# A hybrid network of four layers on one core: indirect scatters and gathers held to two, four and two transfers under way

## The chip, the cores and the metric

The kernel runs on one core of one Trainium2 chip. The metric is the time of one execution on the device in microseconds (us). Engines are written as the profile writes them: PE is TensorE, DVE is VectorE, ACT is ScalarE, POOL is GpSimd and SP is SyncE. POOL issues the indirect transfers, which are gathers and scatters of whole rows by a list of row numbers. SP issues nearly all the plain ones.

## The reference, cut to what matters

Four layers are applied in turn to x of 4 x 1024 tokens by 256 floats: a recurrent time mix, a mixture of experts, a retention layer, and the same mixture of experts again with the same weights.

```python
x = x + attn_a(layernorm(x))     # time mix
x = x + ffn(layernorm(x))        # "moe1"
x = x + attn_b(layernorm(x))     # retention
x = x + ffn(layernorm(x))        # "moe2"

def ffn(x):                       # n = 4096 tokens, E = 64 experts, K = 4 choices a token
    logits = flat @ router_w
    _, topk_idx = top_k(logits + router_bias, K)
    topk_scores = normalised softmax scores of the K choices
    g = silu(flat @ wg[e]); u = flat @ wu[e]
    routed = sum over the K choices of score * (g * u) @ wd[e]
    shared = sum over 2 shared experts, every token
    return routed + shared
```

## The kernel before

The tokens stand in SBUF as 32 tiles of 128 tokens. A call of `experts` runs one mixture of experts in three stages, and it is called twice.

**Route.** Eight blocks of four tiles. For each block DVE and PE choose four experts for each token and compute a slot, that is a row of a DRAM buffer in which tokens of one expert lie together (`slots_of`). POOL then scatters the normalised tokens into these rows: 16 scatters a block, one for each tile and choice, each of 128 rows of 1 KB, so 128 scatters in a layer (`route_gpsimd`, line 855). PE, ACT and DVE meanwhile run shared experts. SP loads the weights `w_gu` (8 MB) when the stage starts. After each block's scatters have landed it loads a piece of `w_d` into the place where the block's tokens were, and near the stage's end it loads the larger pieces (line 638).

**Experts.** 96 pairs of tiles of 128 slots. SP loads a pair once all scatters have landed (line 1067), PE multiplies, and DVE copies the result into one of four buffers (`keep_y`, line 1264). In the first layer SP stores it. In the second POOL scatters it straight to the token's place, two scatters for each pair, so 192 in all (`experts_gpsimd`, line 1193). `keep_y` waits until the buffer that it takes has been read out, four pairs back.

**Sum.** In the second layer SP loads the four results of each token. In the first POOL gathers them, four gathers for a tile (`Choices.gather`, line 457): 32 gathers for the first eight tiles in `sum_gpsimd`, and the other 96 while the retention layer runs. DVE adds each with its weight (line 485). The gathers in the retention layer already wait, each until the one two before it has landed (`apart=True`). Those of `sum_gpsimd` do not.

POOL takes its instructions in the order of the program. A scatter waits for its block's slots, but for no earlier scatter. SP too takes its loads in order.

Of the kernel before, what the change touches and what calls it, by code (L numbers as in the profile page):

```python
# [435 lines left out]
class Choices:  # L436
# [8 lines left out]
        if t - self.first >= self.G:  # L445
            engine.wait_ge(self.sem("added"), 2 * self.K * ((t - self.first - self.G) // 2 + 1))

    def gather(self, pool, t, apart=False):

        self.free(pool, t)  # L450
        for i in range(self.K):
            before = self.K * (t - self.first) + i - 2
            if apart and before >= 0:
                turn, place = divmod(before // self.K, self.G)
                pool.wait_ge(self.sem(f"in{(self.first + place) % self.G}_{i % 2}"),
                             16 * (self.K // 2 * turn + before % self.K // 2 + 1))
            pool.indirect_dma_start(out=self.ring[:, t % self.G, i, :], in_=self.k.slots.y, out_offset=None,  # L457
                                    in_offset=bass.IndirectOffsetOnAxis(ap=self.k.slot[:, t, i:i + 1], axis=0))\
                .then_inc(self.sem(f"in{t % self.G}_{i % 2}"), 16)
# [33 lines left out]
def experts(nc, k, phase, turn, scatters, early, sum_tiles, router_w, router_bias, w_gu, w_d, sw_gu, sw_d, out=None):  # L493
# [5 lines left out]
    K = 4  # L499
    KH = D // P  # L500
    BLK = 4
    N = BLK * P
    NB = NT // BLK
# [93 lines left out]
        late_sht = arena.take(LATE_HRING, N)  # L597
        assert arena.at <= E * D + 2 * KH * E * F
    AHEAD = 3
    LANDED = 16 * BLK * K  # L600
    WD_LOADS = NB + 2
    assert 1 <= FB < NB - AHEAD + 2

# [2 lines left out]
    with ExitStack() as ctx:  # L606
# [21 lines left out]
        def route_sync(sp):  # L628
            sp.dma_start(rw, router_w.rearrange("(h p) n -> p h n", p=P)).then_inc(sem("rw"), 16)
            for j in range(BLK):  # L630
                sp.dma_start(bias[:, j, :], router_bias.rearrange("(o e) -> o e", o=1).to_broadcast([P, E]))\
                    .then_inc(sem("rw"), 16)
            sp.dma_start(sgu, sw_gu.rearrange("(h p) n -> p h n", p=P)).then_inc(sem("shared_w"), 16)
            sp.dma_start(sd, sw_d.rearrange("(j p) n -> p j n", p=P)).then_inc(sem("shared_w"), 16)
            sp.dma_start(wgu, w_gu.rearrange("(h p) e n -> p h e n", p=P)).then_inc(sem("wgu"), 16)

            def load_down(first, end):
                sp.dma_start(wd[0:F, first:end], w_d[first:end].rearrange("e f d -> f e d")).then_inc(k.wd_in, 16)

            assert XN_END % D == 0 and SGU_END % D == 0  # L640
            for n in range(NB):
                if n == NB - 2:
                    sp.wait_ge(sem("tile_expert"), 1)
                    sp.dma_start(slots.expert.rearrange("(p j) -> p j", j=2), tile_expert_i[0:NX // 2])\
                        .then_inc(sem("expert_out"), 16)
                    sp.wait_ge(sem("expert_out"), 16)
                    sp.dma_start(expert_row[0:1], slots.expert.rearrange("(o n) -> o n", o=1)).then_inc(sem("expert_in"), 16)
                if n == NB - 1:
                    sp.wait_ge(sem("gu_full"), SH * FB)
                    load_down(XN_END // D, SGU_END // D)  # L650
                    sp.wait_ge(sem("picks_done"), NB)
                    load_down(SGU_END // D, E)
                if n < NB - 1:
                    sp.wait_ge(sem(f"landed{n}"), LANDED)
                    load_down(BLK * n * W // D, BLK * (n + 1) * W // D)
            sp.wait_ge(sem("expert_in"), 16)
            sp.wait_ge(sem("wgu"), 16)
            hand_over(sp, "slots")
# [169 lines left out]
        def route_gpsimd(pool):  # L828
            pool.iota(tile_no[0:NX // 2], [[P, 2]], base=0, channel_multiplier=2 * P,
                      allow_small_or_imprecise_dtypes=True).then_inc(sem("tables"), 1)  # L830
            powers = Chain(pool, sem("power_steps"))

            def power(first, end):
                pool.wait_ge(sem("var_ready"), end)
                powers.link(pool.tensor_tensor(rstd[:, first:end], rstd[:, first:end],
                                               k.minus_half[:, 0:BLK * (end - first)].rearrange("p (n j) -> p n j", j=BLK),
                                               ALU.pow))
                pool.tensor_tensor(offset[:, first:end], offset[:, first:end], rstd[:, first:end], ALU.mult)\
                    .then_inc(sem("moments_ready"), end - first)

            if scatters:
                pool.iota(xn[:, :, D + K:D + 2 * K], [[K * P, NT], [1, K]], base=-slots.NOWHERE, channel_multiplier=K,
                          allow_small_or_imprecise_dtypes=True).then_inc(sem("tables"), 1)
            power(0, 1)
            power(1, 2)
            power(2, 5)
            pool.wait_ge(k.slots_zeroed, 16 * k.ZEROINGS * (1 + scatters))
            pool.wait_ge(sem("tables"), 2 if scatters else 1)
            for n in range(NB):
                pool.wait_ge(sem("xn_done"), BLK * (n + 1))  # L850
                pool.wait_ge(sem("slots_ready"), n + 1)
                for j in range(BLK):
                    t = BLK * n + j
                    for i in range(K):
                        pool.indirect_dma_start(out=x_slots, in_=xn[:, t, :], in_offset=None,  # L855
                                                out_offset=bass.IndirectOffsetOnAxis(ap=slot[:, t, i:i + 1], axis=0))\
                            .then_inc(sem(f"landed{n}"), 16)
                if n == 1:
                    power(5, 8)
            pool.wait_ge(sem("moments_ready"), NB)  # L860
            hand_over(pool, "slots")
# [199 lines left out]
        def experts_sync(sp):  # L1061
# [8 lines left out]
                sp.wait_ge(exp_sem("y_kept"), n + 1)  # L1070
                sp.dma_start(y_v[n], ytile[:, n % YRING]).then_inc(exp_sem(f"y_out{n % YRING}"), 16)

            sp.wait_ge(sem(f"landed{NB - 1}"), LANDED)
            load(0)
            load(1)
            if scatters:
# [109 lines left out]
        def experts_gpsimd(pool):  # L1186
            if scatters:
                for n in range(NP):
                    if n % 2 == 0:
                        pool.wait_ge(exp_sem("targets"), n // 2 + 1)  # L1190
                    pool.wait_ge(exp_sem("y_kept"), n + 1)
                    for j in range(2):
                        pool.indirect_dma_start(  # L1193
                            out=slots.y_of, in_=ytile[:, n % YRING, j, :], in_offset=None, bounds_check=slots.pairs - 1,
                            oob_is_err=False, out_offset=bass.IndirectOffsetOnAxis(
                                ap=goes_to[:, 2 * n + j:2 * n + j + 1], axis=0))\
                            .then_inc(exp_sem(f"y_out{n % YRING}"), 16)
# [214 lines left out]
        def sum_gpsimd(pool):  # L1412
            if not scatters:
                for place in range(YRING):
                    pool.wait_ge(exp_sem(f"y_out{place}"), Y_LANDED * NP // YRING)
                for t in range(sum_tiles):
                    choices.gather(pool, t)

        def sum_vector(dve):
            def multiply(q):  # L1420
# [79 lines left out]
def retention(nc, k, w_qk, w_vg, w_o, b_q, b_k, b_vg, b_o, gn_w, gn_b, gamma, batches, zeroes):  # L1500
# [74 lines left out]
    with ExitStack() as ctx:  # L1575
# [325 lines left out]
        def _(pool):  # L1901
# [54 lines left out]
            layernorm_power(1)  # L1956
            def gather(b, tiles):
                for t in tiles:
                    choices.gather(pool, TB * b + t, apart=True)

            gather(1, [0, 1])
            pool.wait_ge(sem("decay"), 16 * 4 * CH)
# [329 lines left out]
```

## Time and profile before

| what | value |
|---|---|
| median of 3 runs | 1583.02 us (1582.27 to 1587.88) |
| profiled execution, its own time | 1583.98 us |
| its span, first to last instruction | 1582.3 us |
| busy: PE, DVE, POOL, ACT | 81%, 70%, 59%, 43% |
| mean granted clock of TensorE | 0.909 |

The span is 1.7 us shorter than the execution's own time. Busy shares are averages over stages which differ, so they do not say what a stage waits for; the rows further down are read stage by stage. In rows, q0 is the queue of POOL's indirect transfers and q1 that of SP's.

### The profile page before, as it was taken

The numbers are of one execution on the slowest core, as the hardware profiler recorded it, in microseconds if no ns is written. First come the engines' busy times: TensorE is split into PE (matmuls) and PEld (weight loads), VectorE is DVE, ScalarE is ACT, GpSimd is POOL, SyncE is SP. The second block draws the span as 40 slices with busy tenths as digits, with TensorE's granted clock in tenths as the row PEclk, the third lists the DMA queues.
The fourth block names the chain that finished last, engine by engine and source line by source line (L and its number), as shares of the span: only waits on it lengthen the run. The fifth ranks groups of instructions, "written<-read, shape, count | busy, mean of one in ns | idle before, by whom it ended". The sixth has DMA issues, their size and how long they took to land. (4 is left out here: it accounts for less than half of the span.)

```text
span 1582.3 us, 24645 instructions
## 1 busy us (share of the span) xinstructions
PE 1280.1 (81%) x7400; PEld 870.5 (55%) x7400; DVE 1108.0 (70%) x2768; ACT 687.8 (43%) x1463; POOL 937.0 (59%) x1064
## 2 busy tenths in 40 slices
PE   6588566998799997786679899765999688888784
PEld 2244343665688883444446565642665566666542
DVE  4899887776366663437548683678777388888868
ACT  4999421221466662141233433321222377677520
POOL 2999647777555555355575713027777377777710
PEclk9799867999999998896979999867999799999987
DMA  9900072323788874253533511063332766664187
GB/s 359 411 1 0 2 292 101 108 102 110 235 276 274 276 257 149 67 151 102 218 104 105 220 42 81 2 253 120 110 107 102 207 201 195 211 193 154 45 305 266
DMA packets 116747, 257.63 MB, mean 163 GB/s; under 512 B 22759, under 2 KB 44686, under 8 KB 116116
## 3 DMA queue, kind: packets, MB, share of 16 engines
q1 hardware_dynamic: 88436, 188.51, 34.6%
q0 software_dynamic: 27648, 67.70, 12.6%
q8 instruction: 53, 0.87, 0.2%
q14 instruction: 66, 0.54, 0.1%
q10 hardware_dynamic: 544, 0.00, 0.0%
HBM read 124.76 MB, written 139.75 MB: 167 GB/s over the span
## 5 line engine op out<-in xcount | busy, mean ns | idle before, releaser
L855 POOL DMA_INDIRECT slots_x<-arena,slot x256 | 272.3, 1064 | 105.5 <-issue 74.1
L1193 POOL DMA_INDIRECT pairs_y<-arena x192 | 188.5, 982 | 79.2 <-issue 44.9
L1112 PE MATMUL moe_narrow<-arena 128*128 128x128 f32 x1536 | 208.4, 279 | 30.9 <-DVE arena L1256 30.1
L1112 PEld LDWEIGHTS moe_narrow<-arena 128*128 128x128 f32 x1536 | 187.7, 193 | 42.7 <-issue 41.3
L700 PE MATMUL moe_wide<-arena 128*128 128x512 f32 x384 | 187.4, 635 | 17.8 <-DVE arena L966 17.8
L457 POOL DMA_INDIRECT arena<-slots_y,slot x128 | 134.4, 1050 | 99.5 <-DMA arena<-slots_y,slot 64.8
L1256 DVE TENSOR_TENSOR arena<-arena,moe_narrow 64x128 f32<-64x128 f32 x384 | 111.6, 291 | 95.7 <-ACT arena L1160 88.3
L485 DVE SCALAR_TENSOR_TENSOR residual<-arena,gate,residual 128x256 f32<-128x256 f32 x256 | 119.6, 536 | 61.7 <-DMA arena<-slots_y,slot 46.9
L1154 ACT ACTIVATE arena<-moe_narrow 128x512 f32<-128x512 f32 x192 | 114.6, 597 | 102.8 <-PE moe_narrow L1112 55.7
L1101 PE MATMUL moe_narrow<-ident,arena 128*128 128x128 f32 x768 | 125.7, 288 | 16.6 <-DMA arena<-slots_x 16.5
L1264 DVE COPY arena<-moe_wide 128x512 f32<-128x512 f32 x192 | 128.2, 688 | 7.3 <-DMA pairs_y<-arena 2.7
L700 PEld LDWEIGHTS moe_wide<-arena 128*128 128x128 f32 x384 | 76.6, 206 | 98.1 <-issue 97.0
L1170 ACT ACTIVATE arena<-arena 64x256 f32 x288 | 118.5, 411 | 25.9 <-issue 10.4
L785 ACT ACTIVATE arena<-moe_wide 128x512 f32<-128x512 f32 x48 | 28.7, 597 | 221.6 <-PE moe_wide L700 221.6
L1125 PE MATMUL moe_wide<-arena 64*128 64x256 f32 x768 | 122.1, 415 | 2.6 <-DVE arena L1264 1.5
L1101 PEld LDWEIGHTS moe_narrow<-ident,arena 128*128 128x128 f32 x768 | 85.5, 144 | 63.3 <-issue 61.8
L1056 POOL COPY arena<-arena 128x256 f32 x192 | 70.7, 398 | 80.0 <-PE moe_narrow L1112 68.1
L711 PE MATMUL moe_narrow<-arena 128*128 128x256 f32 x384 | 93.1, 396 | 14.4 <-DVE arena L966 12.7
L1686 PE MATMUL ret_pj<-arena 128*128 128x512 f32 x192 | 94.3, 634 | 10.1 <-ACTq L1822 5.6
L711 PEld LDWEIGHTS moe_narrow<-arena 128*128 128x128 f32 x384 | 74.0, 198 | 27.2 <-DVE arena L966 14.3
L2038 DVE TENSOR_TENSOR arena<-ret_sc,arena 128x512 f32<-128x512 f32 x128 | 79.4, 682 | 12.3 <-PE ret_sc L1733 8.3
L1160 ACT ACTIVATE arena<-moe_narrow 64x256 f32<-64x256 f32 x192 | 72.0, 375 | 18.1 <-PE moe_narrow L1112 14.1
(259 smaller groups left out, 2398.8 us busy)
## 6 DMA issues: line engine op xcount, KB each, us to landing
slots_x<-arena SPq DMA_DIRECT2D x48, 528.0 KB, 5.2
arena<-slots_x SPq DMA_DIRECT2D x96, 264.0 KB, 3.3
slots_x<-arena SPq DMA_DIRECT2D x48, 512.0 KB, 15.1
arena<-slots_x SPq DMA_DIRECT2D x96, 256.0 KB, 3.7
slots_y<-arena SPq DMA_DIRECT2D x96, 256.0 KB, 3.3
arena<-w_gu SPq DMA_DIRECT2D x2, 8192.0 KB, 31.0
arena<-pairs_y SPq DMA_DIRECT2D x32, 512.0 KB, 5.1
residual<-x SPq DMA_DIRECT2D x8, 512.0 KB, 8.8
```

What stands on the lines that cost most here:

```text
L457: pool.indirect_dma_start(out=self.ring[:, t % self.G, i, :], in_=self.k.slots.y, out_offset=None, in_offset=bass.IndirectOffsetOnAxis(ap= ...
L485: dve.scalar_tensor_tensor(tile, self.ring[:, place + j, i, :], weight, tile, ALU.mult, ALU.add)\
L700: last = pe.matmul(bank[:, :], sgu[:, h, at:at + P], xnt[n % TRING][:, h, :], start=h == 0, stop=h == KH - 1)
L711: last = pe.matmul(down_ps[:, i, :], sht[:, (SH * n + m) % HRING, at:at + P], sd[:, m, :], start=m == 0, stop=m == SH - 1)
L855: pool.indirect_dma_start(out=x_slots, in_=xn[:, t, :], in_offset=None, out_offset=bass.IndirectOffsetOnAxis(ap=slot[:, t, i:i + 1], axis=0))\
L1101: last = pe.transpose(xt_ps[n % 2][:, (j * KH + h) * P:(j * KH + h + 1) * P], xin[:, n % XRING, j, h * P:(h + 1) * P], k.ident[:, :])
L1112: last = pe.matmul(h_ps[n % 2][:, j * P:(j + 1) * P], weights[:, n % 3, j, h, :], xt[:, n % XTRING, (j * KH + h) * P:(j * KH + h + 1) * P] ...
L1125: last = pe.matmul(y_ps[n % 2][:, j, 0:D], ht[rows, n % HTRING, j * P:(j + 1) * P], wd_pair[rows, n % HTRING, :], start=True, stop=True)
L1154: act.activation(xt[:, n % XTRING], xt_ps[n % 2][:, :], ACT.Copy).then_inc(exp_sem("xt_read"), 1)
L1170: act.activation(wd_pair[j * F:(j + 1) * F, n % HTRING, :], down_of(held[n][j]), ACT.Copy)\
L1193: pool.indirect_dma_start(out=slots.y_of, in_=ytile[:, n % YRING, j, :], in_offset=None, bounds_check=slots.pairs - 1, oob_is_err=False, o ...
L1264: dve.tensor_copy(ytile[:, n % YRING], y_ps[n % 2][:, :, 0:D]).then_inc(exp_sem("y_kept"), 1)
```

## The change

Three places get a limit on the transfers that POOL may have under way.

```diff
-    def gather(self, pool, t, apart=False):
+    def gather(self, pool, t, under_way):
...
-            before = self.K * (t - self.first) + i - 2
-            if apart and before >= 0:
+            before = self.K * (t - self.first) + i - under_way
+            if before >= 0:
...
-    LANDED = 16 * BLK * K
+    UNDER_WAY = 2
+    LANDED = 16 * BLK * K // UNDER_WAY
...
                 if n < NB - 1:
-                    sp.wait_ge(sem(f"landed{n}"), LANDED)
+                    for nth in range(UNDER_WAY):
+                        sp.wait_ge(sem(f"landed{nth}"), LANDED * (n + 1))
                     load_down(BLK * n * W // D, BLK * (n + 1) * W // D)
...
                     for i in range(K):
+                        nth = K * t + i
+                        if nth >= UNDER_WAY:
+                            pool.wait_ge(sem(f"landed{nth % UNDER_WAY}"), 16 * (nth // UNDER_WAY))
                         pool.indirect_dma_start(out=x_slots, in_=xn[:, t, :], in_offset=None,
                                                 out_offset=bass.IndirectOffsetOnAxis(ap=slot[:, t, i:i + 1], axis=0))\
-                            .then_inc(sem(f"landed{n}"), 16)
+                            .then_inc(sem(f"landed{nth % UNDER_WAY}"), 16)
...
-            sp.wait_ge(sem(f"landed{NB - 1}"), LANDED)
+            for nth in range(UNDER_WAY):
+                sp.wait_ge(sem(f"landed{nth}"), LANDED * NB)
...
                     pool.wait_ge(exp_sem("y_kept"), n + 1)
+                    if n >= 2:
+                        pool.wait_ge(exp_sem(f"y_out{(n - 2) % YRING}"), Y_LANDED * ((n - 2) // YRING + 1))
...
-                    choices.gather(pool, t)
+                    choices.gather(pool, t, 2)
...
-                    choices.gather(pool, TB * b + t, apart=True)
+                    choices.gather(pool, TB * b + t, 2)
```

No transfer is added, removed or moved past another. What changes is what POOL waits for. In the listings below a semaphore stands under the name that its number had first in the program.

On POOL, at the start of the first layer's route, before the change: the first two blocks.

```order
L855 DMA slots_x<-arena,slot 24576x256 [waits mix_op_full,moe1_slots_ready,moe1_tables,slots_zeroed]
L855 DMA slots_x<-arena,slot 24576x256 x15
L855 DMA slots_x<-arena,slot 24576x256 [waits moe1_slots_ready,mix_op_full]
L855 DMA slots_x<-arena,slot 24576x256 x15
L835 TENSOR_TENSOR arena<-arena,minus_half 128x12 [waits moe1_var_ready]
```

The same place with the change (`mix_x4` and `mix_x5` are the semaphores of the even and the odd scatters).

```order
L860 DMA slots_x<-arena,slot 24576x256 [waits mix_sums_ready,moe1_slots_ready,moe1_tables,slots_zeroed]
L860 DMA slots_x<-arena,slot 24576x256
L860 DMA slots_x<-arena,slot 24576x256 [waits mix_x4]
L860 DMA slots_x<-arena,slot 24576x256 [waits mix_x5]
L860 DMA slots_x<-arena,slot 24576x256 [waits mix_x4]
```

Each scatter from the third on now carries a wait of its own.

On POOL, in the second layer's experts, before the change: the scatters of the pairs 1 to 3, two for each pair.

```order
L1193 DMA pairs_y<-arena 16384x256 [waits moe1_tables]
L1193 DMA pairs_y<-arena 16384x256
L1193 DMA pairs_y<-arena 16384x256 [waits moe1_tables,mix_v_free]
L1193 DMA pairs_y<-arena 16384x256
L1193 DMA pairs_y<-arena 16384x256 [waits moe1_tables]
```

The same place with the change (`mix_sums_ready` and `mix_inverse` are the landings from the first and the second of the four buffers).

```order
L1201 DMA pairs_y<-arena 16384x256 [waits moe1_tables]
L1201 DMA pairs_y<-arena 16384x256
L1201 DMA pairs_y<-arena 16384x256 [waits mix_sums_ready,moe1_tables,mix_exp2]
L1201 DMA pairs_y<-arena 16384x256
L1201 DMA pairs_y<-arena 16384x256 [waits mix_inverse,moe1_tables]
```

From pair 2 on, the first scatter of a pair also waits for both scatters of the pair two before.

## Rows read from the trace of the kernel before

**Rows 1.** The page's parts 1 and 3: engines' busy time; queue, packets, MB, share.

```profile
PE 1280.1 (81%) x7400; PEld 870.5 (55%) x7400; DVE 1108.0 (70%) x2768; ACT 687.8 (43%) x1463; POOL 937.0 (59%) x1064
...
q0 software_dynamic: 27648, 67.70, 12.6%
```

**Rows 2.** The chain that ended last: start us, us, what.

```profile
1241.43 3.74 DMA slots_x<-arena,slot
...
1509.12 2.87 DMA pairs_y<-arena
```

**Rows 3.** Timeline, second layer's route: start, us, what, [idle before <-releaser].

```profile
1062.47 1.08 POOL L855 DMA_INDIRECT slots_x<-arena,slot  x1 [11.28 <-DVEq L945]
...
1130.46 0.96 POOL L855 DMA_INDIRECT slots_x<-arena,slot  x1 [0.31 <-issue]
...
1146.59 1.74 POOL L855 DMA_INDIRECT slots_x<-arena,slot  x1 [0.30 <-issue]
...
1198.15 0.96 POOL L855 DMA_INDIRECT slots_x<-arena,slot  x1 [0.89 <-DVEq L945]
...
1221.96 0.96 POOL L855 DMA_INDIRECT slots_x<-arena,slot  x1 [2.16 <-DVEq L945]
```

**Rows 4.** The scatters' line 855 alone: time from issue to landing.

```profile
DMA to landing us min/median/max: 2.4/2.4/4.3
```

**Rows 5.** DVE's timeline beside the long scatter of 1146.59.

```profile
1146.28 1.22 DVE L936 TENSOR_TENSOR arena<-arena 128x1024 f32<-128x1024 bf16 x1
```

**Rows 6.** Timeline of POOL's gathers in the retention layer, which wait already.

```profile
733.38 0.94 POOL L457 DMA_INDIRECT arena<-slots_y,slot  x1 [0.85 <-DMA arena<-slots_y,slot]
...
736.40 0.94 POOL L457 DMA_INDIRECT arena<-slots_y,slot  x1 [0.83 <-DMA arena<-slots_y,slot]
...
832.83 0.95 POOL L457 DMA_INDIRECT arena<-slots_y,slot  x1 [0.80 <-DMA arena<-slots_y,slot]
...
836.39 0.96 POOL L457 DMA_INDIRECT arena<-slots_y,slot  x1 [1.25 <-DMA arena<-slots_y,slot]
```

**Rows 7.** Line 457 alone, gathers of 829 to 862 us: issue to landing.

```profile
DMA to landing us min/median/max: 2.7/2.8/2.8
```

**Rows 8.** Timeline of the first layer's sum, all engines.

```profile
604.34 1.01 POOL L457 DMA_INDIRECT arena<-slots_y,slot  x1 [10.40 <-DMA slots_y<-arena]
...
644.80 0.94 POOL L457 DMA_INDIRECT arena<-slots_y,slot  x1 [0.30 <-issue]
...
647.64 2.86 DVE L485 SCALAR_TENSOR_TENSOR residual<-arena,gate,residual 128x256 f32<-128x256 f32 x7 [1.73 <-DMA arena<-slots_y,slot]
...
651.24 1.19 PE L1341 MATMUL moe_narrow<-arena 128*128 128x256 f32 x2 [3.63 <-DVE residual L1436]
```

**Rows 9.** Line 457, 604 to 650 us: who waited for it (us, times).

```profile
  DVE residual L485: 25.5, 6
```

**Rows 10.** DMA queues from 1062.5 to 1066.4 us, and what was issued.

```profile
q1 hardware_dynamic: 47, 1.54, 91.7%
...
slots_x<-arena,slot POOLq DMA_INDIRECT x4
```

**Rows 11.** DMA queues from 1066.4 to 1069 us.

```profile
q0 software_dynamic: 77, 0.25, 24.7%
```

**Rows 12.** DMA queues from 1233.5 to 1238.9 us, and what was issued.

```profile
q0 software_dynamic: 37, 0.11, 7.2%
...
slots_x<-arena,slot POOLq DMA_INDIRECT x6
```

**Rows 13.** SP's timeline near the end of the second route.

```profile
1229.99 2.03 SPq L638 DMA_DIRECT2D arena<-w_d  x3
```

**Rows 14.** DMA issues over the span: KB each, median us to landing.

```profile
arena<-w_d SPq DMA_DIRECT2D x1, 1536.0 KB, 13.2
```

**Rows 15.** Timeline of the second layer's experts: POOL's scatters and SP's loads.

```profile
1355.41 0.98 POOL L1193 DMA_INDIRECT pairs_y<-arena  x1 [0.30 <-issue]
1356.69 0.98 POOL L1193 DMA_INDIRECT pairs_y<-arena  x1 [0.30 <-DVE arena L1264]
...
1355.23 11.10 SPq L1067 DMA_DIRECT2D arena<-slots_x  x6
```

**Rows 16.** DMA queues from 1356.3 to 1358.2 us.

```profile
q0 software_dynamic: 4, 0.02, 2.1%
```

**Rows 17.** DMA queues from 1358.2 to 1359.9 us.

```profile
q0 software_dynamic: 129, 0.38, 58.7%
```

**Rows 18.** Line 1193 alone: what ended POOL's idle time (us, times).

```profile
  issue: 44.9, 147
```

## The prediction

> **What bounds the kernel now.** The page comes first. No engine is busy throughout: PE has 81%, POOL 59% [rows 1]. So the question is which stage ends with a transfer of POOL's, and I read those stages one by one.
>
> The chain of waits shows two such places. The second route ends with the last scatter and 3.74 us until it has landed; only then does SP load the first expert tiles. The second layer's experts end with the last scatter of y and 2.87 us [rows 2]. The first route has the same code, the same counts and the same pattern of rows, so I price it like the second. Third, the timeline of the first sum shows DVE waiting for gathers: 25.5 us in six waits, the last one until 647.64, and behind it PE until 651.24 [rows 8, 9].
>
> Inside a route POOL is not the pace. Its scatters start 1.26 us apart (0.96 busy and 0.30 of idle time), a little more when one is long. From 1130.46 to 1198.15 three blocks take 67.7 us, 22.6 each. Before the last two blocks it waits for slots, 0.89 and 2.16 us [rows 3]. So DVE and PE pace the blocks, and POOL has about 3 us in hand before the last one. In the y stage it is the other way round: a scatter of 0.98 us starts every 1.28 us, and 147 of the 192 follow on their predecessor with nothing else to wait for [rows 15, 18]. There POOL is the pace.
>
> **The price of one wait.** The trace has a model of the new wait, the gathers in the retention layer. Their landing takes 2.8 us [rows 7]. Gather and second-next gather start 3.02 us apart, 733.38 and 736.40 [rows 6]: landing plus about 0.25 us. Where another wait stands ahead of it, as before the first gather of a tile, it is 3.56 us, 832.83 to 836.39: landing plus 0.76.
>
> A scatter lands after 2.4 us [rows 4]. Held to two, scatter and second-next are 2.65 us apart, against 2.52 now. That is 0.13 for two, if nothing else is on the queues. A scatter that lands later by some time now passes that time on to POOL; until now it passed on nothing.
>
> The Trainium skill, "DMA: Bandwidth & Descriptors", section "Anatomy of one DMA — SWDGE (gpsimd) path", fits 2.0 us and the bytes over 436 GB/s to one transfer. For 128 KB that makes 2.3 us, an estimate: two under way would then allow one each 1.15 us, and the limit would never be felt. The trace's landing is longer.
>
> **Term 1, the first sum: +6 us.** 32 gathers start from 604.34 to 644.80, 1.25 to 1.3 apart [rows 8]. With two under way a pair takes 3.02 us, and the last would start at 604.34 + 15 x 3.02 + 1.25 = 650.9, 6.1 later. DVE and PE stand behind it, and PE's last matmuls of the stage follow at once. The bounds are 4 us (DVE finds something to do while it waits) and 7.5 us (each of eight tiles costs a little more). I take 6.
>
> **Term 2, the two routes: +19 us.** In each there are three parts.
>
> (a) *The start.* The first scatter is issued at 1062.47 while `w_gu` is being loaded. From 1062.5 to 1066.4 four scatters are issued and not one packet of their queue moves [rows 10]. Then to 1069 there are 77 [rows 11]. A transfer is 48 packets: 27648 [rows 1] over 576 transfers (128 scatters in each route, 128 gathers, 192 scatters of y), so the first has landed near 1069. Now the third scatter starts at 1065; then it waits until about 1069. This is 4 us late, in both routes.
>
> (b) *The run.* 7 blocks of 16 scatters at 0.065 each is 7 us. The 3 us in hand go off. Something more is hidden: a scatter is long when DVE runs a long operation as it starts, as 1146.59, 1.74 us beside line 936 [rows 3, 5], and a POOL that waits anyway loses less by that. If all were hidden, the last block would start 4 − 3 = 1 us late, and if nothing 4 + 7 − 3 = 8. I take 4.5, in the middle. Against it, each route has six more loads of `w_d` during the run which can hold a transfer to the longest landing, 4.3 us [rows 4]: at 1.9 us each this adds up to 11 us. I keep that for the range.
>
> The rule to the long scatters is in the Trainium skill, "SBUF — State Buffer", section "SBUF: two separate sides": DVE and GpSimd share a port pair that one of them holds for a whole instruction, and descriptors can't be written meanwhile. The trace agrees: the scatter of 1146.59 ends 0.83 us after the operation that was running.
>
> (c) *The end.* The large pieces of `w_d` are issued at 1229.99 [rows 13], and one of 1.5 MB takes 13.2 us [rows 14]. From 1233.5 to 1238.9 POOL issues six scatters and only 37 packets of its queue move, not one transfer [rows 12]. Now these scatters pile up and land soon after each other when the load lets up, the last 3.74 us after its issue. With two under way POOL issues nothing for about 8 us, and six or seven scatters remain to be issued at 1.33 each: last landing near 1240 + 8 + 2.4 = 1250.4, against 1245.2. That is 5 us, bounds 2 (more get through) and 7. SP's load waits for block 6, so it can't slip ahead of the last block.
>
> A route is later by 4.5 + 5 = 9.5, the two by 19. Bounds from the parts: 2 x 3 = 6 and 2 x (8 + 7 + 8) = 46. What follows waits for the landing, and so shifts with it.
>
> **Term 3, the y stage: +8 us.** The new wait lets a pair's first scatter start when the second of the pair two before has landed. Natural spacing of these two is 3 x 1.284 = 3.85 us. The wait stands on instructions ahead of the scatter, so I use landing + 0.76. At 2.4 us of landing it needs 3.16 and costs nothing. But SP's loads of tiles go out beside it: with a scatter issued at 1355.41 only 4 packets move from 1356.3 to 1358.2, and 129 from there to 1359.9 [rows 15 to 17]. So both scatters of that pair land near 1359.9, the second 3.2 us after its issue: 3.96, which is 0.1 too long. Every second pair meets such a load. 47 of them at 0 to 0.5 us give bounds of 0 and 24. I take 0.17 each, near the row, 8 us.
>
> **The retention layer: 0.** Its gathers have the same wait before and after [rows 6]. SP's waits are on the same transfers, split in two semaphores.
>
> **Sum.** 6 + 19 + 8 = 33. The profiled execution took 1583.98, so 1617.0. The median before, 1583.02, is 1 us below it, which is less than the rounding of my terms.
>
> **The rivals.**
>
> *The limit is hardly felt* (A): POOL's run hides the waits, y costs nothing, and only the starts, the ends and the sum remain: 6 + 2 x (1 + 4) + 0 = 16, so 1600. For it speaks the slack of 3 us and that 3.16 is below 3.85; against it that a wait passes on each late landing.
>
> *POOL becomes the pace of the route* (B): each further load's delay adds, so that waiting adds to every block, not only to the first and the last, and most of the bound of y comes in: 6 + 2 x 15 + 16 = 52, so 1636. It decides from a mean landing of about 2.7 us instead of 2.4: a pair then takes 2.95 and 16 scatters 23.6, a whole us more than the 22.6 that a block has now [rows 3]. The maximum of 4.3 speaks for it [rows 4].
>
> *Not slower* (C): landings fall when fewer transfers share the queues. Place: the route. Price: if a scatter with one companion lands in under 2.27 us, two under way keep the pace of 1.26 and only starts and ends count, and these would be paid back by quicker loads: 1584, no change. Against it: the minimum of the landings is 2.4 already, and gathers with two under way still need 2.7 at least [rows 7]. The Trainium skill's page named above, in the same section, would give this result with its 2.3 us.
>
> *The long scatters come from a full queue* (D), and vanish with the limit. The last block has one, 0.5 us, and before it DVE paces; so even then a route gains under 1 us and the rest of the sum stays. It changes no number.
>
> **How the numbers follow.** About 0.5%, 8 us, is what a measurement of this kernel can tell from no change. Chances: the forecast 0.57 (1606 to 1628), A 0.20, B 0.15, C 0.08. From them: faster 0.02 (a part of C), same 0.06, slower 0.92. The range takes in most of A and half of B: 1597 to 1643.
>
> **What would show it.** The scatters of a route should start about 1.33 us apart and wait for a DMA, not for "issue"; the third should start 6 us after the first. The gathers of the sum should stand 3.02 apart in twos, with PE's last matmuls of that stage 6 us later after its start. Last scatter to first scatter of a route: now 179 us, then 188. The y stage, from first to last scatter: now about 192 x 1.284 = 246.5 us [rows 15], then 254. I am wrong if scatters still start 1.26 apart, if the route's end is set by another engine, or if the y stage waits at every pair.

## The result and the profile after

The changed kernel takes 1687.3 us (median of 10 runs), the kernel before 1583.46 us beside it. The ratio is 1.0656 (95% interval 1.0632 to 1.0681). That is 104 us slower. The prediction was 1617 us with a range up to 1643, so the direction was right and the size three times too small. The profiled execution took 1693.4 us, with a span of 1691.7.

What each stage takes can be read from the first and the last start of its indirect transfers. Here are the rows of the four stages of the kernel before, each from the view of one line (count, ns of one, first and last start).

```profile
L855 POOL DMA_INDIRECT slots_x<-arena,slot x128: 954/960/1915, 222.1 to 401.6; - x128
L855 POOL DMA_INDIRECT slots_x<-arena,slot x128: 956/960/2017, 1062.5 to 1241.4; - x128
L457 POOL DMA_INDIRECT arena<-slots_y,slot x32: 942/946/1276, 604.3 to 644.8; - x32
L1193 POOL DMA_INDIRECT pairs_y<-arena x192: 978/980/1055, 1262.6 to 1509.1; - x192
```

The same four with the change:

```profile
L860 POOL DMA_INDIRECT slots_x<-arena,slot x128: 954/959/1912, 220.8 to 427.8; - x128
L860 POOL DMA_INDIRECT slots_x<-arena,slot x128: 954/960/1846, 1093.8 to 1299.9; - x128
L457 POOL DMA_INDIRECT arena<-slots_y,slot x32: 940/945/1249, 629.9 to 678.4; - x32
L1201 POOL DMA_INDIRECT pairs_y<-arena x192: 977/980/1083, 1320.7 to 1616.7; - x192
```

| stage, first to last start (us) | before | after | longer by | predicted |
|---|---|---|---|---|
| first route | 179.5 | 207.0 | 27.5 | 9.5 |
| second route | 178.9 | 206.1 | 27.2 | 9.5 |
| first sum | 40.5 | 48.5 | 8.0 | 6 |
| y | 246.5 | 296.0 | 49.5 | 8 |

These add up to 112 us. The profiled execution became 109.4 longer (1693.4 less 1583.98). The rest of the span, outside the four stages, went from 936.9 to 934.1 us. These 2.8 us are about what the routes get back at their ends: SP's first load behind a route goes out 1.6 and 1.3 us sooner after the route's last scatter. So the loss lies in the four stages, and not in a lower granted clock outside of them (its mean is 0.888 instead of 0.909).

**The routes.** POOL's timeline shows the start, the run and the end of the second route (start, us, what, and in brackets the idle time before).

```profile
1093.77 1.08 POOL L860 DMA_INDIRECT slots_x<-arena,slot  x1 [11.08 <-DVEq L950]
1095.16 0.96 POOL L860 DMA_INDIRECT slots_x<-arena,slot  x1 [0.30 <-issue]
1102.04 0.96 POOL L860 DMA_INDIRECT slots_x<-arena,slot  x1 [5.92 <-DMA slots_x<-arena,slot]
...
1122.93 0.96 POOL L860 DMA_INDIRECT slots_x<-arena,slot  x1 [0.83 <-DMA slots_x<-arena,slot]
...
1172.45 0.96 POOL L860 DMA_INDIRECT slots_x<-arena,slot  x1 [0.97 <-DMA slots_x<-arena,slot]
...
1245.27 0.96 POOL L860 DMA_INDIRECT slots_x<-arena,slot  x1 [0.82 <-DMA slots_x<-arena,slot]
...
1271.37 0.96 POOL L860 DMA_INDIRECT slots_x<-arena,slot  x1 [0.97 <-DMA slots_x<-arena,slot]
...
1275.81 0.96 POOL L860 DMA_INDIRECT slots_x<-arena,slot  x1 [0.30 <-issue]
1283.77 0.96 POOL L860 DMA_INDIRECT slots_x<-arena,slot  x1 [7.00 <-DMA slots_x<-arena,slot]
```

The third scatter waits 5.92 us. Block 1 starts at 1122.93, 29.2 us after the first scatter. Before it was 21.8, by this row and the first of [rows 3]:

```profile
1084.24 0.96 POOL L855 DMA_INDIRECT slots_x<-arena,slot  x1 [0.30 <-issue]
```

Blocks 3 to 5 took 67.7 us [rows 3] and take 72.8 now (1172.45 to 1245.27). POOL no longer waits for slots before the last two blocks, so its small reserve is gone. In the last block, which starts at 1271.37, two scatters are in the queue and POOL stands for 7.00 us. The queues in that time, as against [rows 12]:

```profile
q1 hardware_dynamic: 1754, 1.78, 96.0%
q0 software_dynamic: 96, 0.27, 9.8%
```

From 1274.6 to 1283.5 us 1754 packets of SP's loads moved, and 96 of POOL's, which are exactly its two scatters. None of the 96 moved from 1276 to 1281 us, while SP's loads moved 1017. SP's last three loads of `w_d`, with the large pieces among them, start here (SP's timeline):

```profile
1271.93 1.95 SPq L639 DMA_DIRECT2D arena<-w_d  x3
```

That is 0.56 us after the block's first scatter; before the change it was 8.03 us after it (1229.99 less 1221.96, [rows 13, 3]). So 13 of the block's 16 scatters are still to be issued when the queue is free again, and not six or seven. Over the whole route POOL now waits for landings:

```profile
POOL slots_x L860 <- DMA slots_x<-arena,slot: 62.8, 96, 7.0
```

**The y stage.** The list of waits from 1320 to 1616 us (who waits for whom, us, times, the longest) seems to blame DVE (19.8 of the 80.8 us stand before the stage's first scatter, as 20.2 us did before the change):

```profile
POOL pairs_y L1201 <- DVE arena L1272: 80.8, 41, 19.8
...
DVE arena L1272 <- DMA pairs_y<-arena: 67.7, 42, 3.4
```

The chain of waits tells more. It hangs on landings all through (start, us, what):

```profile
1416.54 3.74 DMA pairs_y<-arena
1420.37 0.70 DVE arena L1272
1422.41 6.24 DMA pairs_y<-arena
1428.74 0.70 DVE arena L1272
1430.78 4.61 DMA pairs_y<-arena
```

Each such step is the second scatter of an even pair. 3.74 us after 1416.54 it has landed, at 1420.28; 2.13 us later, at 1422.41, the second scatter of the next even pair starts. That 2.13 is 0.85 until POOL's first scatter and 1.28 to its second. Two pairs thus take a landing and 2.13 us. At POOL's own pace they take 5.14 [rows 15: four times 1.284], so a landing may take 3.0 us. Here it takes 3.74 to 6.24. The timeline around one of them shows why (all engines; rows between them left out):

```profile
1428.74 0.69 DVE L1272 COPY arena<-moe_wide 128x512 f32<-128x512 f32 x1 [3.32 <-DMA pairs_y<-arena]
...
1429.50 0.98 POOL L1201 DMA_INDIRECT pairs_y<-arena  x1 [3.54 <-DVE arena L1272]
...
1430.55 0.17 DVE L1255 TENSOR_SCALAR arena<-arena 128x4 int32<-128x4 f32 x1
...
1430.78 0.98 POOL L1201 DMA_INDIRECT pairs_y<-arena  x1 [0.30 <-issue]
1430.85 13.80 SPq L1072 DMA_DIRECT2D arena<-slots_x  x6
```

The landing at 1428.65 releases DVE's copy and POOL's first scatter together. (The copy waits for its buffer, four pairs back; the scatter waits for the pair two back; at this point both are the same pair. So the DVE named as POOL's releaser was only last by a little.) DVE goes on to find the targets of two tiles and ends at 1430.72, and SP then issues the next two loads at 1430.85. POOL's second scatter starts at 1430.78. Before, the load went out 0.18 us before the *first* scatter of a pair [rows 15].

**The first sum** came out near the forecast: 8.0 us, a little over its bound of 7.5. DVE now waits 31.7 us for gathers, against 25.5 [rows 9], and PE's last matmuls start 54.9 us after the first gather, against 46.9 [rows 8].

```profile
681.14 2.86 DVE L485 SCALAR_TENSOR_TENSOR residual<-arena,gate,residual 128x256 f32<-128x256 f32 x7 [3.37 <-DMA arena<-slots_y,slot]
684.74 5.56 PE L1349 MATMUL moe_narrow<-arena 128*128 128x256 f32 x15 [5.27 <-DVE residual L1444]
```

### The profile page after: what moved, and what is told of

It reads as the page before. It is cut to its first block and busy times, and to the rows that moved or that the text cites. A ratio compares the mean times of both kernels' runs of the same rounds, so it can differ in the third digit from the quotient of the medians.

```text
span 1691.7 us, 24706 instructions
## 1 busy us (share of the span) xinstructions
PE 1296.4 (77%) x7400; PEld 882.7 (52%) x7400; DVE 1093.6 (65%) x2768; ACT 688.2 (41%) x1463; POOL 923.8 (55%) x1064
## 5 line engine op out<-in xcount | busy, mean ns | idle before, releaser
L860 POOL DMA_INDIRECT slots_x<-arena,slot x256 | 259.7, 1014 | 172.0 <-DMA slots_x<-arena,slot 125.6
L1201 POOL DMA_INDIRECT pairs_y<-arena x192 | 188.3, 981 | 128.4 <-DVE arena L1272 80.8
L1118 PE MATMUL moe_narrow<-arena 128*128 128x128 f32 x1536 | 216.2, 286 | 30.0 <-DVE arena L1264 29.1
L1118 PEld LDWEIGHTS moe_narrow<-arena 128*128 128x128 f32 x1536 | 195.5, 199 | 41.4 <-issue 39.8
L1107 PE MATMUL moe_narrow<-ident,arena 128*128 128x128 f32 x768 | 129.6, 295 | 70.0 <-DMA arena<-slots_x 69.3
L1272 DVE COPY arena<-moe_wide 128x512 f32<-128x512 f32 x192 | 128.2, 689 | 71.1 <-DMA pairs_y<-arena 67.7
L1131 PE MATMUL moe_wide<-arena 64*128 64x256 f32 x768 | 127.0, 428 | 36.0 <-DVE arena L1272 31.9
L787 ACT ACTIVATE arena<-moe_wide 128x512 f32<-128x512 f32 x48 | 28.7, 598 | 220.6 <-PE moe_wide L702 220.6
L1131 PEld LDWEIGHTS moe_wide<-arena 64*128 64x128 f32 x768 | 64.8, 191 | 58.5 <-issue 42.1
L713 PEld LDWEIGHTS moe_narrow<-arena 128*128 128x128 f32 x384 | 73.8, 197 | 27.3 <-DVE arena L971 14.4
```

Of the source, the lines that this page charges most:

```text
L713: last = pe.matmul(down_ps[:, i, :], sht[:, (SH * n + m) % HRING, at:at + P], sd[:, m, :], start=m == 0, stop=m == SH - 1)
L1107: last = pe.transpose(xt_ps[n % 2][:, (j * KH + h) * P:(j * KH + h + 1) * P], xin[:, n % XRING, j, h * P:(h + 1) * P], k.ident[:, :])
L1118: last = pe.matmul(h_ps[n % 2][:, j * P:(j + 1) * P], weights[:, n % 3, j, h, :], xt[:, n % XTRING, (j * KH + h) * P:(j * KH + h + 1) * P] ...
L1131: last = pe.matmul(y_ps[n % 2][:, j, 0:D], ht[rows, n % HTRING, j * P:(j + 1) * P], wd_pair[rows, n % HTRING, :], start=True, stop=True)
L1201: pool.indirect_dma_start(out=slots.y_of, in_=ytile[:, n % YRING, j, :], in_offset=None, bounds_check=slots.pairs - 1, oob_is_err=False, o ...
L1272: dve.tensor_copy(ytile[:, n % YRING], y_ps[n % 2][:, :, 0:D]).then_inc(exp_sem("y_kept"), 1)
```

## The experiments

The theory: a limited stage costs time where landings take longer than the room that the limit leaves, and long landings come from SP's loads; in the y stage these loads have been re-timed by the limit itself. The rivals are a fixed price for each wait, full buffers between DVE and POOL, and stages that disturb each other. All kernels below, unless it says otherwise, are the kernel before with the one edit.

### One place at a time

```diff
  routes_only: UNDER_WAY = 2 in the routes, nothing else
  y_only:   +  if n >= 2: pool.wait_ge(y_out of pair n - 2)
  sum_only: -  choices.gather(pool, t)
            +  choices.gather(pool, t, apart=True)
```

> Only the scatters of the two routes are limited to two under way; the first sum and y are as before. Theory (each limited stage pays for itself, since what follows waits for its last landing): first to last scatter of a route takes 206 to 207 us instead of 179 in both layers, +27 each, less about 1 us of the last landing, so +50 to +54 in all, near 1635; the sum (40.5 us) and the y stage (246.5 us) stay as before. Rival (the limits feed on each other: a route that ends late changes the clock and the phase of the later stages, and the y stage is long for that reason): the y stage is longer than 255 us here too, and the time is over 1645.

Measured: 1634.54 us against 1579.05 before, ratio 1.0358 (1.0323 to 1.0394). The routes take 205.9 and 206.6 us, the y stage 246.8.

> Only the scatters of y are limited to four under way; routes and sum as before. Theory: the y stage is long by itself, 290 to 298 us from first to last scatter instead of 246.5, so +46 to +51, near 1632. Rival (the y stage is only long behind the limited routes): under 255 us, at most +8, as the prediction had it.

Measured: 1621.78 us, ratio 1.0275 (1.0241 to 1.031). The y stage is long by itself, but at 283.7 us somewhat less than behind the limited routes, and less than the 290 to 298 that I expected:

```profile
L1195 POOL DMA_INDIRECT pairs_y<-arena x192: 977/980/1099, 1256.0 to 1539.7; - x192
```

> Only the 32 gathers of the first sum are limited to two under way. Theory: first to last gather 48 us instead of 40.5, and what follows is later by the same: +7 to +9, near 1591. Rival (the retention layer has slack and takes it back): 0 to +3.

Measured: 1591.35 us, ratio 1.0082 (1.005 to 1.0115). The three excesses are 55.5, 42.7 and 12.3 us, 110 together, against 104 for the whole. So within the intervals the stages pay one by one, and the retention layer gives nothing back.

### Which part of a route

```diff
+    HELD = (0,)              # block_first
+    HELD = range(1, NB - 1)  # blocks_between
+    HELD = (NB - 1,)         # block_last
...
+                        if n in HELD and nth >= 2:
+                            pool.wait_ge(sem(f"landed{n}_{i % 2}"), 16 * (nth // 2))
```

> In both routes only the 16 scatters of block 0 are held to two under way; blocks 1 to 7, the sum and y are free as before. Theory (three separate losses in a route): the wait for the third scatter, during which the load of w_gu holds the queue, and the waits behind it make block 1 start 7 us later than before; about 2.5 us of that are taken back where POOL used to wait before the last two blocks. First to last scatter 183 to 185 us instead of 179, +9 to +12 for the two routes. Rival (the start is a pile-up that clears by itself, and all of the 27 us a route comes from the later blocks): 179 to 180 us, time +0 to +2.

Measured: 1586.49 us against 1580.74, ratio 1.0034 (1.0014 to 1.0054). The routes take 181.6 and 184.4 us. The delay is there, but the free blocks behind it give more of it back than I reckoned.

> In both routes only blocks 1 to 6 are held to two under way; the first and the last block are free. Theory: each of these blocks takes 1 to 3 us more, 13 us a route in all, and 2.5 of it is covered by what POOL used to wait: first to last scatter 188 to 191 us, +20 to +24 for the two routes. Rival (the run is hidden, as the prediction had it, and the whole loss lies at the two ends): 179 to 182 us, time under +6.

Measured: 1594.24 us, ratio 1.0083 (1.0054 to 1.0111). The routes take 185.2 and 190.2 us. The run costs, but 13.5 us and not the 20 to 24 that I expected, and the first route falls short of the theory's number.

> In both routes only the last block of 16 scatters is held to two under way. Theory: POOL stands while the large loads of w_d hold the queue and has the rest of its scatters still to issue after that: the block takes 28.5 us instead of 19.5, last landing after 2.4 instead of 3.7 us: first to last scatter near 188, and +14 to +18 for the two routes. Rival (the scatters could not have landed earlier anyway, since the same load holds them in the queue too): +0 to +5.

Measured: 1602.09 us, ratio 1.0129 (1.0089 to 1.017). The routes take 191.3 and 189.4 us. The end alone costs most, 21.4 us, where I expected 14 to 18. The three excesses, 5.8, 13.5 and 21.4, add up to 41 us of 55. A likely reason, not shown by itself, is that each free stretch recovers something that the whole limit does not let it recover.

### The loads that hold the queue

The whole change, with the loads out of the way:

```diff
+            few = E // 2 if scatters else E
+            sp.dma_start(wgu[:, :, 0:few], ... [:, :, 0:few])
...
-                    load_down(XN_END // D, SGU_END // D)
-                    load_down(SGU_END // D, E)
...          (both issued behind the experts' first tiles instead)
```

> All of the change, with two loads out of the way: the two large pieces of w_d of each route (1.5 MB and 512 KB) are issued behind the first tiles of the experts, and in the second layer half of w_gu is not loaded at all, so that its load is over before the first scatter (the experts there compute with what stood in that place). Theory (the losses at the ends are the loads on the queue): the last block takes 21 to 23 us instead of 28.5 in both routes; block 0 takes 21 to 22 us in the second route, but still 27 in the first, whose load is whole; first to last scatter near 199 in the first and 194 in the second route. Rival (the loss is in the waits themselves, wherever they stand): 206 to 207 us in both, as in the whole change. The time itself tells little, since the experts get w_d later.

The kernel leaves out the second half of `w_gu` in the second layer, so only the lengths of its routes are read; one execution took 1691.58 us. Measured (routes of 199.0 and 196.5 us):

```profile
L860 POOL DMA_INDIRECT slots_x<-arena,slot x128: 954/960/2001, 221.2 to 420.2; - x128
L860 POOL DMA_INDIRECT slots_x<-arena,slot x128: 954/959/2001, 1101.7 to 1298.2; - x128
```

With the same waits, the routes are 8.0 and 9.6 us shorter. The last block takes 21.9 and 22.0 us instead of 28.7 and 28.5, so the end is the pieces of `w_d`. Block 0 of the second route, where half of `w_gu` is away, takes 23.8 us (1101.66 to 1125.44) instead of 29.2; in the first, whose load is whole, it takes 30.4, against 29.0 with the whole change. So the start is the load of `w_gu`. Blocks 1 to 6 stay long without these loads: 146.8 and 150.7 us, against 139.3 and 137.7 in the kernel before. Of the 19.5 us that the first route is still too long, 9.7 are in block 0 and 7.5 in these six blocks; of the 17.6 of the second, 13.0 are in the six.

> Only the routes are limited, to four under way instead of two. Theory (a scatter waits when the landing of the one that many places before takes longer than that many spacings): four spacings of 1.26 give 5.0 us less 0.25, so that ordinary landings of 2.4 us and those of 3 to 4 us beside small loads and long operations cost nothing. What stays are the two ends: the fifth scatter waits for the first, which lands after 6.5 us, +2; and at the large loads of w_d four instead of two scatters are in the queue, two spacings less than the 9 to 11 us of the run that held the last block alone, +6 to +9. First to last scatter 183 to 189 us instead of 206, time +10 to +20 over before. Rival (a price for each wait, whatever it waits for): 200 us or more, time over +40.

Measured: 1594.47 us against 1582.12, ratio 1.0067 (1.0044 to 1.0089), and 185.1 and 187.2 us a route:

```profile
L860 POOL DMA_INDIRECT slots_x<-arena,slot x128: 955/961/2012, 221.5 to 406.6; - x128
L860 POOL DMA_INDIRECT slots_x<-arena,slot x128: 955/961/1997, 1066.2 to 1253.4; - x128
```

There are about as many waits as with two, but most of them are met already. A large price for each wait, whatever it waits for, is excluded; what counts is the landing against the room.

### The y stage

Six under way instead of four: pair n waits for pair n - 3.

> Only the scatters of y are limited, to six under way instead of four: pair n waits for pair n-3. Theory (a loop from a scatter over its landing back to the next start, in which the landing of 4 to 6 us is what is too long): three pairs at 2.57 us give 7.7 us of room less 1.28 and 0.85, that is 5.6 us for a landing, and nearly all landings are shorter; y stage 246 to 252 us, the time +0 to +5. Rival (each wait costs POOL a fixed price, or the wait chains POOL to DVE): half of the 49 us or more stays, +25 and up.

Measured: 1580.43 us against 1579.05, ratio 1.001 (0.9992 to 1.0028): no change.

```profile
L1195 POOL DMA_INDIRECT pairs_y<-arena x192: 977/980/1056, 1258.9 to 1505.4; - x192
```

246.5 us, as before. One pair more of room hides nearly every landing.

```diff
  y_ring6 (on y_only):
-    XRING, XTRING, YRING, RING = (8, 2, 4, 8) if scatters else (5, 3, 4, 8)
+    XRING, XTRING, YRING, RING = (6, 2, 6, 8) if scatters else (5, 3, 4, 8)
```

> The limit on y alone, with six buffers for y instead of four (and six for the loaded tiles instead of eight, to make room). Nothing is left out. The list of waits says that POOL waits 80.8 us for DVE's copies of y, and DVE 67.7 us for landings. Theory (these names are of the event that came last; the loop is scatter, landing, next scatter, and buffers are not in it): the y stage stays at 275 to 298 us. Rival (the buffers are full, so that DVE holds up POOL): with two more of them the y stage falls under 262 us.

Measured: 1617.67 us against 1579.87, ratio 1.0237 (1.0205 to 1.0269).

```profile
L1195 POOL DMA_INDIRECT pairs_y<-arena x192: 977/980/1093, 1259.3 to 1542.4; - x192
```

283.1 us, as with four buffers. So the time that the list of waits puts down to DVE is not a lack of buffers. (The loaded tiles have two buffers fewer in this run; SP's loads still go out behind the second scatter, at 1337.77 after 1337.70.)

```diff
  y_tails (on y_only), for the tiles from the ninth pair on:
-                sp.dma_start(xin[:, n % XRING], x_v[n])
+                sp.dma_start(xin[:, n % XRING, :, D:], x_v[n][:, :, D:])
```

> The limit on y alone, and from the ninth pair on the loads of the second layer bring only the 8 last columns of a tile (which hold the targets); the 256 others are left out, so the experts there compute with old tokens. Theory (the loads are what holds the landings back): a landing is 2.4 us, two pairs need 4.5 of 5.14 us, y stage 246.5 to 249 us. Rival (the waits themselves, or POOL's chain with DVE, cost the time): still 275 us or more.

The kernel leaves out the 256 columns of values, so only the length of the stage is read; one execution took 1590.13 us. Measured:

```profile
L1198 POOL DMA_INDIRECT pairs_y<-arena x192: 977/980/1053, 1262.2 to 1515.3; - x192
```

253.1 us. Without the loads' bytes 31 of the 37 us are gone. Some 6.6 us stay, in a few pairs that wait about 1 us each; what delays those was not found.

```diff
  y_shift (on y_only):
                 for n in range(XRING, NP):
+                    sp.wait_ge(exp_sem("xt_full"), n - n % 2 - XRING + 4)
                     load(n)
```

> The limit on y alone, and the loads of tiles in the second layer go out later: each pair of loads also waits for PE's transposes of three more tiles of that ring, about 1.3 us after where they go now. Nothing is left out. Theory (phase: the landing that POOL waits for also lets DVE go on, DVE releases the two loads of tiles, and these meet the second scatter of the same pair each time, which then lands after 4 us and more instead of 2.4): the loads now meet the scatters of the odd pair, whose landing has room; y stage 247 to 258 us instead of 284 to 296, time +0 to +12 over before. Rival (loads make landings longer wherever they fall, and four under way are too few for that): 275 us or more, time over +28.

Measured: 1615.24 us against 1579.87, ratio 1.0222 (1.0193 to 1.025), y stage 279.8 us. This run settled nothing, because the loads did not move. The added wait was met by then, and they still follow the second scatter:

```profile
1333.78 0.98 POOL L1196 DMA_INDIRECT pairs_y<-arena  x1 [0.30 <-issue]
1333.90 6.99 SPq L1067 DMA_DIRECT2D arena<-slots_x  x4
```

```diff
  y_phase (on y_only):
+                    sp.wait_ge(exp_sem("y_kept"), max(n - n % 2 - XRING - 2, 1))
                     load(n)
```

> The limit on y alone; each pair of tile loads in the second layer now also waits for DVE's copy of one more y, which moves it from 0.07 us behind the second scatter of the even pair to 1.5 us behind it, to the first scatter of the odd pair. Nothing is left out. (The wait in the run before this one was met already: the loads still went out 0.03 us behind that scatter, so that run did not move what it meant to move.) Theory (phase: what costs is that the loads meet the second scatter of a pair, the last to land): now they meet a first scatter, whose landing has 1.28 us more; second scatters land in 2.4 to 3.0 us; y stage 250 to 260 us, the 253 of the run without the loads as a floor; time +5 to +14 over before. Rival (a load makes the pair that it meets late wherever it falls): 275 us or more, time over +28.

Measured: 1600.69 us against 1582.12, ratio 1.0116 (1.0095 to 1.0136). The loads now go out with the first scatter of a pair:

```profile
1345.46 0.80 SPq L1067 DMA_DIRECT2D arena<-slots_x  x2
1345.49 0.98 POOL L1196 DMA_INDIRECT pairs_y<-arena  x1 [0.30 <-DVE arena L1267]
1346.78 0.98 POOL L1196 DMA_INDIRECT pairs_y<-arena  x1 [0.30 <-DMA pairs_y<-arena]
```

and the stage is 262.4 us:

```profile
L1196 POOL DMA_INDIRECT pairs_y<-arena x192: 977/980/1052, 1259.6 to 1522.0; - x192
```

No landing of the stage takes more than 3.5 us. The same loads, the same limit, one more wait, and 21 of 37 us are gone. The stage lies 2 us over the theory's span and the time 5 us over it, so the phase is the larger part and not the whole.

### The old limit

The retention layer's gathers had a limit of two before the change. Taking that away from the kernel before:

```diff
-                    choices.gather(pool, TB * b + t, apart=True)
+                    choices.gather(pool, TB * b + t)
```

> Before, with the old limit of two on the retention layer's gathers taken away too: no indirect transfer waits for another. If such waits cost POOL's stages time wherever they are, the retention layer's gathers are quicker and the time falls by up to 10 us; if PE sets that layer's time, as the prediction took it, it stays within 3 us.

Measured: 1548.36 us against 1579.87, ratio 0.9791 (0.9751 to 0.9831). It beats both kernels. The 96 gathers, before and then without the limit:

```profile
L457 POOL DMA_INDIRECT arena<-slots_y,slot x96: 940/951/4442, 676.2 to 915.2; - x96
...
DMA to landing us min/median/max: 2.7/2.8/8.7
```

```profile
L457 POOL DMA_INDIRECT arena<-slots_y,slot x96: 942/953/4040, 674.5 to 873.9; - x96
...
DMA to landing us min/median/max: 2.7/4.5/8.1
```

A single gather lands later, 4.5 instead of 2.8 us, and all of them end 40 us sooner. It missed my expectation of at most 10 us.

## Why the prediction was wrong

**Term 1, the sum: right in its place, a little too small.** 6 us forecast with a bound of 7.5, 8.0 in the stage, and the rest of the kernel shifted with it.

**Term 2, the routes: right in its three places, mis-sized in each.** 19 us forecast, 55 measured from first to last scatter. To the last landings it is 52, above even the bound of 46. (That bound takes 8 us for the loads of `w_d` in the run, where the working ahead of it has 11.)

- (a) *The start* was 4 us. The third scatter starts 8.3 us after the first (1093.77 to 1102.04) instead of two spacings, 2.7; that is 5.6. With the waits behind it block 0 is 7.4 longer. Alone it costs little (5.8 us in two routes), because free blocks recover.
- (b) *The run* was to make the last block start 4.5 us late, start and slack included; it starts 18.1 us late (177.6 us after the first scatter instead of 159.5). This is the step that failed in the routes: the price of the added waits, 7 us, of which half was to be hidden. Blocks 1 to 6 take 148.4 us (1122.93 to 1271.37) instead of 137.7 (stretch, its length, POOL's scatters busy; before, then after):

```profile
1084.24:1221.96 137.72, 103.15 (x96) 0.95 0.31 107
1122.93:1271.37 148.44, 96.98 (x97) 0.94 0.28 99
```

  The scatters are busy for 6.2 us less, so the waits did hide in long scatters, and more than I had allowed. But the rest of the stretch, in which POOL mostly stands, grew by 16.9 us, from 34.6 to 51.5, although POOL no longer waits some 3 us there for slots. The loads of `w_d` in the run, which I kept for the range only, are a part: landings beside them take 2.8 to 3.3 us instead of 2.4. They are not all of it. This landing is the second longest of the six blocks in the chain, and from 1182.5 to 1187.5 us not one packet of SP's moved (the chain, then the queue):

```profile
1182.67 4.53 DMA slots_x<-arena,slot
...
q0 software_dynamic: 144, 0.41, 22.8%
```

  So the sentence of the theory that long landings come from SP's loads does not hold for every one in the run.
- (c) *The end* was 5 us. The block takes 28.5 us (to 1299.9) instead of 19.5, and its last landing is 1.3 sooner: 7.8. The stand was near the forecast, 7.00 us of the 8, but 13 scatters were left behind it instead of six or seven, because the loads now start with the block and no longer in its middle. I had held their phase fixed. The kernels `block_last` and `loads_moved` confirm the place and the cause.

**Term 3, the y stage: the step that failed most.** The form was right: landing plus about 0.8 us against 3.85. The mis-sized number is the landing beside a load. I took 3.2 us from [rows 15 to 17], where the load goes out with the first scatter. Under the limit it goes out with the second, and that one then lands after 3.7 us and more. 0.17 us for each of 47 became about 0.8 (`y_only`) to 1.1 (the whole change). I held the phase of the loads fixed, though they wait for DVE and DVE waits for a landing. My upper bound of 24 us came from the same phase and so was no bound.

**The rivals.** B, in which POOL becomes the pace of the route and most of y's bound comes in, was nearest in kind, at 1636 still 51 us short. A and C are refuted by the lengths of the stages. Rival C's landings of under 2.27 us did not come in the routes: the chain has 2.42 us for scatter after scatter with one companion. (The 2.3 us that the prediction names beside C would not have met C's own condition either.) D is refuted too. Long scatters stay with two under way, though fewer and shorter, as here beside DVE:

```profile
1104.52 1.23 DVE L941 TENSOR_TENSOR arena<-arena 128x1024 f32<-128x1024 bf16 x1
1104.73 1.85 POOL L860 DMA_INDIRECT slots_x<-arena,slot  x1 [0.47 <-DMA slots_x<-arena,slot]
```

All 17 scatters of more than 1.15 us in the second route before, and all 13 after, end 0.82 to 0.84 us after such a TENSOR_TENSOR of DVE (one of the 13 after a shorter one, of 0.43 us). So their length goes with DVE's operation, and not with what is in the queue.

None of the prediction's own signs of being wrong came: the scatters no longer start 1.26 us apart, POOL's transfers still end the routes, and y waits at every second pair and not at every pair. Those signs did not test what failed, which is how late the landings are.

**What stays open:** why the y stage is 296 us behind limited routes and 284 alone, the last 6.6 us of `y_tails`, how much of the run's 10.7 us belongs to each of the late landings, and what holds a landing where no load moves, as at 1182.67.

## What to carry to other kernels

A limit of N transfers is free only while N spacings exceed the longest landing plus its wait, and that landing must be judged in the phase that the limit itself brings about: ask what else the awaited landing releases, and whether that meets the next transfer. Where landings vary, two more transfers under way can make nearly the whole difference (four to six in y: 43 us to nothing that can be told from it; two to four in the routes: 55 us to 12). When a change adds limits and loses, try the limits that are there already; here the one untouched was worth 2.1%.

## What the runs showed of the hardware

While a large load of SP runs, POOL's queue can stand still for microseconds. From 1276 to 1281 us 1017 packets of SP's loads moved and none of POOL's two issued scatters; their 96 came in the 2.5 us after that. Before the change not one packet of four issued scatters moved beside `w_gu` [rows 10], and 37 of the 288 of six beside `w_d` [rows 12]. The Trainium skill, "DMA: Bandwidth & Descriptors", section "SWDGE vs HWDGE vs iDMA", says that an engine goes round its queues in turn. By turns of one packet each the 96 would have been through after 192, about 1 us at that rate, an estimate; the trace does not agree, and the measurement decides. Whether the packets wait in the queue or come to it late, no run here shows.

More gathers under way make each one later and the whole quicker (4.5 against 2.8 us, and 199.4 against 239.0 us for 96). So a short landing is no sign that a limit helps.
